# Moving z1's transposes behind W's product in a software-pipelined GNN and expert layer

## The edit

Three streams change their order within a step, and no instruction is added or taken away. TensorE does T2 after W's product and ahead of the second-layer product. ScalarE does `norm_x` ahead of `high2`. VectorE does the one-hot of the edge window ahead of `low2`.

```diff
 # ScalarE, one step
                 if s.back(S_T3).exists():
                     high3(s.back(S_T3))
+                if s.back(-1).exists() and s.at_least(1):
+                    norm_x(s.back(-1))
                 if s.back(S_T2).exists():
                     high2(s.back(S_T2))
-                if s.back(-1).exists() and s.at_least(1):
-                    norm_x(s.back(-1))
                 if s.back(S_W).exists():
                     relu(s.back(S_W))
 # TensorE, one step
                 if s.back(S_T3).exists():
                     T3(s.back(S_T3))
-                if s.back(S_T2).exists():
-                    T2(s.back(S_T2))
                 if s.back(-1).exists():
                     edge_sums(s.back(-1))
                 if s.back(S_W).exists():
                     Wmm(s.back(S_W))
+                if s.back(S_T2).exists():
+                    T2(s.back(S_T2))
                 if s.back(S_F2).exists():
                     F2mm(s.back(S_F2))
 # VectorE, one step
                     mean_var(1, s.back(S_STATS))
-                if s.back(S_T2).exists():
-                    low2(s.back(S_T2))
                 if s.back(-2).exists():
                     if s.known() and s.c + 2 < OWN:
                         own_onehot(s.back(-2))
                     else:
                         window_onehot(s.back(-2))
+                if s.back(S_T2).exists():
+                    low2(s.back(S_T2))
                 if g.exists():
                     hidden(g)
```

## What the kernel has to compute

```python
# x: 10000 x 512; 12500 edges (2500 random ones and one self-loop per node), sorted by dst
h   = layernorm(x) @ W.T + b                                  # W: 512 x 512
agg = segment_sum(dis[src] * dis[dst] * h[src], dst)          # dis = 1 / sqrt(degree)
x1  = x + relu(agg)
z1  = layernorm(x1)
logits = z1 @ Wg + bg                                         # 8 experts, top 2, softmax over the two
hid = relu(z1 @ W1 + b1); hs = relu(z1 @ Ws1 + bs1)           # 8 x 32 hidden and 32 shared
out = x1 + sum_e comb_e * (hid_e @ W2_e + b2_e) + 0.5 * (hs @ Ws2 + bs2)
```

## Baseline

| What | Value |
|---|---|
| time, median of 3 runs (lowest to highest) | 674.96 us (674.52 to 676.13) |
| the profiled execution: its time, its span | 674.82 us, 673.0 us |
| granted TensorE clock, mean over the span | 0.99 |
| busy: TensorE, its weight loads, VectorE, ScalarE, GpSimd | 94%, 81%, 79%, 52%, 64% |
| the chain that ended last, by engine | PE 85%, DVE 7%, POOL 3%, ACT 2% |
| idle time of the weight loads of T2 (line 999) until z1 (ScalarE, line 807) | 3.8 us, 14 times |
| idle time of TensorE from 60 to 640 us until `low2` (line 1316) | 0.3 us, once |

### Its profile

One profiled execution on the slowest core, in us unless ns is written; L12 is line 12 of the kernel. 1 busy time (PEld: TensorE's weight loads), 2 busy tenths in 40 slices (PEclk: granted clock), 3 DMA queues, 4 the chain that ended last, 5 costly groups with the idle time before them and its releaser, 6 DMA issues.

```text
span 673.0 us, 14693 instructions
## 1 busy us (share of the span) xinstructions
PE 633.6 (94%) x3677; PEld 546.9 (81%) x3677; DVE 529.4 (79%) x1657; ACT 350.9 (52%) x723; POOL 433.5 (64%) x1138
## 2 busy tenths in 40 slices
PE   2756999999999999999999999999999999999996
PEld 2534888888888888888888888888888888888884
DVE  7989688888788877888877887788778877887764
ACT  1336566655565555665455555555555545554531
POOL 5456778878788887887755555555555555555552
PEclk9979899999999999999999999999999999999999
DMA  7430444554444455454433342233333433331011
GB/s 177 132 110 16 143 132 158 161 170 148 141 141 141 144 174 167 155 164 162 145 94 95 111 123 94 94 115 117 97 94 109 119 100 94 109 113 61 33 47 51
DMA packets 45867, 79.94 MB, mean 119 GB/s; under 512 B 11190, under 2 KB 11319, under 8 KB 45842
## 3 DMA queue, kind: packets, MB, share of 16 engines
q1 hardware_dynamic: 44082, 73.90, 34.9%
q0 software_dynamic: 1760, 5.77, 2.7%
HBM read 48.34 MB, written 31.31 MB: 118 GB/s over the span
## 4 chain that ended last, share of the span: by engine, by line
PE 85%; DVE 7%; POOL 3%; ACT 2%; issue 2%; DMA 0%; SPq 0%; ACTq 0%; POOLq 0%; DVEq 0%
PE bank L974 68%; PE bank L999 6%; PE bank L968 5%; PE bank L959 2%; PE bank L1016 2%; DVE both L1152 1%; PE bank L1017 1%; DVE both L1167 1%; DVE st L1194 1%; DVE hot_own L1234 1%; POOL rstd L558 1%; DMA cst<-constants_dram 0%; DVE g_stats L1207 0%; DVE hL L1321 0%; POOL g_rstd L536 0%
## 5 line engine op out<-in xcount | busy, mean ns | idle before, releaser
L974 PE MATMUL bank<-wH,split 128*128 128x512 f32 x632 | 212.5, 397 | 0.0
L974 PE MATMUL bank<-w1H,split 128*128 128x296 f32 x632 | 142.0, 299 | 0.3 <-DVE split L1316 0.3
L974 PEld LDWEIGHTS bank<-wH,split 128*128 128x128 f32 x632 | 119.8, 190 | 25.5
L807 ACT ACTIVATE w_nat<-both,shift,scale 128x512 f32<-128x512 f32 x79 | 64.5, 816 | 135.0 <-POOL shift L568 135.0
L974 PE MATMUL bank<-wL,split 128*128 128x512 f32 x316 | 125.7, 398 | 0.0
L974 PEld LDWEIGHTS bank<-w1H,split 128*128 128x128 f32 x632 | 106.6, 188 | 5.1 <-issue 0.9
L800 ACT ACTIVATE both<-bank,dis 128x512 f32<-128x512 f32 x79 | 54.4, 688 | 107.1 <-PE bank L974 107.1
L618 POOL TENSOR_TENSOR both<-both,xr 128x512 f32<-128x512 f32 x79 | 101.8, 1289 | 1.4
L610 POOL TENSOR_TENSOR pick<-same,gw 128x16 f32<-128x16 f32 x79 | 17.1, 216 | 112.4 <-DVE same L1345 111.0
L974 PE MATMUL bank<-w1L,split 128*128 128x296 f32 x316 | 88.3, 299 | 0.0
L1331 DVE COPY lg<-bank 128x8 f32<-128x8 f32 x79 | 13.2, 167 | 88.8 <-PE bank L974 88.2
(11 more groups left out here) (192 smaller groups left out, 1364.9 us busy)
## 6 DMA issues: line engine op xcount, KB each, us to landing
xr<-in_x_dram SPq DMA_DIRECT2D x78, 256.0 KB, 2.7
out_dram<-both SPq DMA_DIRECT2D x78, 256.0 KB, 2.1
win<-edge_rows SPq DMA_DIRECT2D x73, 258.0 KB, 2.8
edge_rows<-staged SPq DMA_DIRECT2D x18, 516.0 KB, 2.7
w_nat<-in_L_gnn_W_dram SPq DMA_DIRECT2D x1, 1024.0 KB, 7.4
edge_rows<-first_rows SPq DMA_DIRECT2D x2, 512.0 KB, 5.2
w_nat<-in_L_ffn_W_dram SPq DMA_DIRECT2D x4, 128.0 KB
w_nat<-in_L_ffn_W_dram SPq DMA_DIRECT2D x1, 512.0 KB
```

The lines of the kernel that those rows point to most:

```text
L807: nc.scalar.activation(z1[:, q, :], x1[:, t.c % RING, :], ACT.Identity, bias=shift[:, 1, q:q + 1], scale=scale[:, 1, q:q + 1]).then_inc(s_ ...
L974: last = mm(out, l, r, start=(i == 0), stop=(i == len(groups) - 1))
```

## A guess before measuring

The prediction took TensorE to bound the loop, busy for 94% of the span. It summed 675 + 15 + 2 - 3 to about 688 us, with 678 to 697 us 8 times in 10 and slower by over 0.3% at 0.82.

## On the chip

The kernel needs nearly the same time, 0.46% more.

The kernel with the change takes 678.00 us (median of 5 runs, 677.51 to 678.97), the kernel before 674.76 us (5 runs, 674.38 to 676.13). The ratio is 1.0046, with a 95% interval of 1.0031 to 1.0061: slower by 3.2 us. The profiled execution has a span of 677.1 us (678.97 us by the clock of the runs, the slowest of the five).

What follows compares the result with a forecast made beforehand.

Steps and rivals of the forecast that it cites:

- the mechanism: T2, high2 and low2 must fit under the second-layer product's seven matmuls (1.63 us); they do not, so F1 starts late.
- about 0.2 us more in each of some 75 steps, 15 us: At F1's start in each step: F1 begins near 411.6 and not 411.36, 15 us over the run.
- the time at which low2 ends: On VectorE ahead of F1: T2 ends at 409.95, high2 runs 410.08 to 410.69, low2 410.72 to 411.38.
- the count: The number of steps that lose time at F1: some 75, at about 0.2 us each.
- up to 3 us: T2's weight loads sat idle until z1 for 3.8 us; behind W's product up to 3 us come back.
- the one-hot ahead of low2: On VectorE in the staging steps: adds about 0.1 us more a step, some 2 us in all.
- the later end of relu: On ScalarE: relu ends half a microsecond later, which nothing waits for, so no cost.
- The strongest way to the other side: T2's and F1's loads hide, semaphores pass faster, only z1's wait goes: 672 us; faster by over 0.3% given 0.08.

## Review

### Why the prediction was wrong

The prediction had the direction and the mechanism, and put 13 us (its terms add up to 14) where 3.2 us were measured.

The main cause of the slowdown is that the first weight load of F1, the first-layer product, waits for z1's low half. With T2 behind W's product, the way T2, ScalarE's copy (high2), VectorE's subtraction (low2) no longer fits under the seven matmuls of the second-layer product. In a step of the second half low2 ends at 405.52 and F1's load starts at 405.59, 0.19 us behind the start of the matmul ahead of it; in the mean F1's second matmul then comes 0.193 us after the first and not 0.136 us. That is 0.057 us of the 0.065 us by which each of the 39 steps of the second half (the late steps) grew, and together these steps make 2.5 of the 3.2 us. Taking only that wait away, by letting F1 wait for the low half ahead of its ninth matmul, brought the late step from 7.566 to 7.533 us and the time from 678.00 to 676.21 us; the same edit in the old order changed nothing (674.76 us). So 1.8 of the 3.2 us are shown to hang on this wait, in the late steps and in the fill. In a late step about half of the growth (0.033 us) goes with it; the cause of the other half is open (below).

The step that failed first is the size of the loss in one step, "about 0.2 us more in each of some 75 steps, 15 us", and in it the time at which low2 ends. Measured from T1's start, low2 ends at 5.75 us (405.52 less 399.77), where the prediction put it at 5.89 (411.38 less 405.49). T2 started 0.06 us earlier than predicted, and high2 started 0.04 us behind T2's recorded end and not the 0.13 us taken from W's product and relu. The page "Perfetto Trace Analysis" of the Trainium skill says, in its section on the Tensor Engine's instructions, that the profiler estimates where a matmul ends. The trace fits that: the gap to the reader is 0.04 us behind one kind of matmul and 0.13 us behind another.

These 0.14 us weigh so much because the first part of a late start was free here. In the late steps F1's load starts in the mean 0.18 us behind the start of the matmul ahead, and F1's second matmul comes 0.05 us later behind that matmul than before the change. In the staging steps of odd tiles it is 0.39 us and 0.26 us, and before the change a load 0.045 us late cost nothing. So some 0.13 us of lateness were hidden, and the rest was paid in full. By that estimate low2 at its predicted time would have made the load 0.31 us late (5.89 and 0.07, less 5.65 for the matmul ahead) and cost some 0.18 us a step, near the predicted 0.2. The page "TensorE: Matmul & The Clock Gate" of the Trainium skill states, in its section on the 32×32 sub-arrays, that a matmul can begin before its weight load completes. The trace fits that: F1's first matmul is recorded from 0.04 us behind the start of a load of 0.19 us.

The second failed step is the count. The loss was put on some 75 steps, and only the 39 late ones are longer for it. In the 30 steps of the staging part (tiles 8 to 38, where rows of the edges are prepared) F1 waits at least as long, and yet they came out 0.7 us shorter in all, 229.87 against 230.60 us. They took 229.9 to 231.3 us in every kernel that was run, wherever TensorE's wait stood: at T2 for z1 in the old order; at F1 for the low half with the change; at T1 for z when F1 waits later; ahead of F1's ninth matmul when z is summed first as well. So a wait of TensorE is not added to that stretch: taking one away brings another. What sets its length instead is probably a loop through GpSimd, ScalarE and VectorE (norms, z1, copies, statistics). In the kernel with the later wait and z summed first, the recorded chain runs once round that loop in 7.68 us, and the mean staging step is 7.70 us. In the other kernels the recorded chain stays on TensorE, and no run shortened the loop by itself, so this stays argued and not shown.

In the staging part two smaller terms were wrong as well. The wait of T2 for z1 did go, but of "up to 3 us" only 0.7 us came back in the staging part, where F1's loads now wait 10.3 us. And the one-hot ahead of low2, put at 2 us, costs nothing: with low2 put back in front, the time was 678.80 us and the staging part 229.96 us. In the step read there VectorE comes to low2 0.27 us behind the end of high2, straight from its statistics.

Two terms were missing. In the two fill steps that run F1 and have no second-layer product yet, nothing hides the way from T2 to F1, and TensorE stands still for 1.5 us each; with T2 put back in these two steps alone the kernel took 677.21 us, so T2's place there accounts for 0.8 us. The last step grew by 0.24 us, in a wait of T1 for z. The late steps (2.5), the fill (0.8), the last step (0.2) and the staging part (-0.7) give 2.8 us of the 3.2 us; the rest is within the interval, which is 1.0 us to either side.

That the later end of relu, which empties W's bank, would cost nothing held: no wait of TensorE for it shows. The strongest way to the other side, 672 us by hidden loads and a returned wait for z1, came true in neither half: the loads hide most of the delay, not all of it, and in the staging part other waits took the place of the wait for z1.

What stays open: with the later wait no wait of TensorE's is recorded from 340 to 640 us, and a late step is still 0.031 us longer than before. 0.007 us of it lie ahead of the second matmul of the second-layer product, 0.004 us between that and F1, and 0.020 us in F1's own matmuls, which come 0.138 us apart instead of 0.136 (1.654 and 1.633 us over twelve). Why F1 runs slower there was not tried.

### What to carry to other kernels

Before moving work behind a long product, write down what then lies between it and its reader on the same engine: a chain of two other engines (1.35 us here from T2's recorded end to the end of low2) must fit under it, in the steady loop and in the fill, where the covering product may not exist yet. Split the reader's wait by what each instruction reads first; here that gave back 1.8 us in the new order and nothing in the old, where the wait was not felt. And where a stretch's waits are to be removed, look whether the stretch is bound by another engine's loop: then a wait taken away comes back at the next semaphore, and only the total over the stretch tells.

### What the runs showed of the hardware

A late weight load cost less than its lateness. F1's first load (0.19 us long) started 0.045, 0.18 and 0.39 us behind the start of the 512-column matmul ahead of it in three groups of steps (means over 14, 34 and 14 steps), and the second 296-column matmul behind it came 0, 0.05 and 0.26 us late, at a granted clock of 1.00. Between the last two groups the loss grew as much as the lateness, so about 0.13 us of it were hidden.

Splitting the eleven transposes of a step into a block of seven and a block of four, with 512-column products between, cost 0.009 us a step. Behind each block the first two 512-column matmuls come 0.317 us apart instead of 0.232. But the first of them starts 0.03 us behind the start of the last transpose, where transposes lie 0.109 us apart, and the two differences nearly cancel.
